# A fused conv, hashed attention and expert layer: even and odd tokens on separate array rows, a shared last hidden chunk, and every step written out in a new order

### What does this kernel compute?

```python
x = x + conv_block(group_norm(x))          # dynamic depthwise 3x3; its softmax over one element gives all-ones weights
t = to_tokens(x)                           # 32 x 256 tokens x 64
# attention on layer_norm(t)
x_ = layer_norm(x, norm1_g, norm1_b)
q = x_ @ q_w                               # 8 heads of 8
rotated = einsum('btf,fhi->bhti', x_, rotations[0]); rotated = concat([rotated, -rotated], -1)
one_hot = one_hot(argmax(rotated, -1), 8)  # 4 hashes x 8 buckets
pooled = einsum('bnf,bhni->bhif', x_, one_hot) / (sum_buckets + 1e-20)
kv = pooled.reshape(B, 32, 64) @ kv_w
attn = where(sumb >= 1, q @ k.T * scale, -max); out = softmax(attn) @ v
x = x + out
x = x + gelu(layer_norm(x, norm2_g, norm2_b) @ fc1_w + fc1_b) @ fc2_w + fc2_b
# experts on layer_norm(t): top 2 of 8, hidden width 682
h = silu(flat @ w1[e].T) * (flat @ w3[e].T)
y = h @ w2[e].T                            # summed over the two experts with their gates
```

### What does the change do?

Four things change together.

1. The last hidden chunk has 42 real columns. Its weights now hold both `w1` and `w3` on each half of the rows, at columns 0 and 64. Rows 0 to 63 take the first 128 tokens of the tile and rows 64 to 127 the last 128, so each matmul of this chunk streams 128 columns where it streamed 256. Its Silu and its product each become two instructions on 64 partitions, beside one of 128x256 for the other chunk of the pair (one of 128x512 for the pair before). In `down` the chunk pair goes as four matmuls of 128 columns where there were two of 256.
2. The first norm's output is turned as full 128x128 blocks, even tokens on partitions 0 to 63 and odd ones on 64 to 127. Rotation, queries and scores then run with 64 rows on either half. The biases, which had come through a 65th row, are added as ACT stores the results. The rotation comes out transposed and is turned back (one ACT store and two transposes more in the chain to the buckets). The mask of empty buckets is no longer an extra key row: an empty bucket takes the mean of all tokens as its key, and a count of zero as its weight in values and denominator.
3. The first two score pairs are issued together; row loads and weight loads of the expert tiles are separate steps.
4. The loops over iterations and bursts are gone on all five engines; each step is written out in one list for each engine, in another order and more finely interleaved. The tiles of each burst and what each buffer holds stay as they were. Of the five lists, a piece of TensorE's is shown.

```diff
...
-            def turn_n1(a, h):
-                if h == 0:
-                    pe.wait_ge(n1_ready, a + 1)
-                if a < MIX:
-                    wait(pe, n1t_ready, 2 * a + h)
-                else:
-                    pe.wait_ge(n1t_ready, 2 * a)
+            def turn_n1(a):
+                pe.wait_ge(n1_ready, a + 1)
+                wait(pe, n1t_ready, a)
+                if a >= MIX:
                     pe.wait_ge(ysum_ready, 2 * BURSTS[a, 1][1] - 2)
-                for j in range(4):
-                    last = turn(n1_bank(a, h)[0:C + 1, j * P:(j + 1) * P], n1[:, 4 * h + j, :], ident)
+                for q in range(NJ // 2):
+                    last = turn(bk0[:, q * P:(q + 1) * P], n1[:, 2 * q:2 * q + 2, :].rearrange("p a c -> p (a c)"), ident)
             def rotate(b):
-                pe.wait_ge(n1t_ready, 2 * b + 2)
+                pe.wait_ge(n1t_ready, b + 1)
+                wait(pe, ssub_ready, 4 * b)
+                for q in range(NJ // 2):
+                    for par in range(2):
+                        last = mm(bk12[q * M:(q + 1) * M, par, 0:P], half_of(par, q_rot_s)[:, C:C + M],
+                                  half_of(par, n1t)[:, q * P:(q + 1) * P], start=True, stop=True)
+                last.then_inc(rot_ready, 1)
+
+            def queries(b):
+                wait(pe, probt_ready, 4 * b)
+                for f in range(2):
+                    for par in range(2):
+                        of_f = half_of(par, n1t).rearrange("c (b f t) -> c b f t", b=2, f=2)[:, :, f, :]
+                        last = mm(bk34[f * C:(f + 1) * C, par, 0:2 * P].rearrange("c (b t) -> c b t", b=2),
+                                  half_of(par, q_rot_s)[:, 0:C], of_f, start=True, stop=True)
+                last.then_inc(q_ready, 1)
+
+            def turn_rotated(b):
+                pe.wait_ge(rott_ready, b + 1)
                 wait(pe, att_read, 2 * b)
-                often = rot_aug[:, :].unsqueeze(1).broadcast_to([C + 1, WIDE // M, M])
-                for j in range(NJ):
-                    last = mm(bk5[:, j * M:j * M + WIDE].rearrange("p (r m) -> p r m", m=M), n1t[:, j * P:(j + 1) * P],
-                              often, start=True, stop=True)
-                last.then_inc(rot_ready, 1)
-
-            def queries(b, h):
-                if h == 0:
-                    wait(pe, probt_ready, 4 * b)
-                mm(bk34[0:C + 1, h, :], q_aug[:, :], n1t[:, h * 512:(h + 1) * 512], start=True, stop=True)\
-                    .then_inc(q_ready, 1)
+                for par in range(2):
+                    last = turn(rot_ps[:, par * P:(par + 1) * P], rot_t[:, par, :], ident)
+                last.then_inc(rot_turned, 1)
...
             def bucket_sums(b):
                 pe.wait_ge(onehot_ready, b + 1)
-                oh_v = onehot[:, :, :].rearrange("p (j h) k -> p j (h k)", j=NJ)
-                for m in range(GB):
-                    for f in range(2):
-                        j = 4 * (m // 2) + 2 * f + m % 2
-                        last = mm(pool_ps[M * m:M * (m + 1), :], oh_v[:, j, :], n1[:, j, :],
-                                  start=f == 0, stop=f == 1)
+                oh_v = onehot[:, :, :].rearrange("p (r q h) k -> p r q (h k)", r=2, q=4)
+                for f in range(2):
+                    for m in range(GB):
+                        q = 2 * (m // 2) + f
+                        mm(total_ps[M * m:M * (m + 1), :], batch_mean, n1[:, 2 * q + m % 2, :],
+                           start=f == 0, stop=f == 1)
+                for f in range(2):
+                    for m in range(GB):
+                        q = 2 * (m // 2) + f
+                        j = 2 * q + m % 2
+                        last = mm(pool_ps[M * m:M * (m + 1), :].rearrange("p (a c) -> p a c", a=2),
+                                  oh_v[:, m % 2, q, :], n1[:, j:NJ + 1:NJ - j, :], start=f == 0, stop=f == 1)
                 last.then_inc(pool_ready, 1)
...
+            def score(b, p, par):
+                f, m = p % 2, 2 * (p // 2) + par
+                return mm(bk12[:, f, par * 256:(par + 1) * 256], half_of(f, qt)[:, par, (p // 2) * P:(p // 2 + 1) * P],
+                          half_of(f, kblk)[:, m, :, :].rearrange("c h m -> c (h m)"), start=True, stop=True)
+
+            def first_scores(b):
+                pe.wait_ge(kblk_ready, b + 1)
+                wait(pe, ssub_ready, 4 * b)
+                for p in range(2):
+                    score(b, p, 0)
+                for p in range(2):
+                    score(b, p, 1).then_inc(s_ready, 1)
+
             def scores(b, p):
-                if p == 0:
-                    pe.wait_ge(kblk_ready, b + 1)
-                wait(pe, ssub_ready, 4 * b + p - 1)
-                for bp in range(2):
-                    j, m = 2 * p + bp, 2 * (p // 2) + bp
-                    last = mm(bk12[:, p % 2, bp * 256:(bp + 1) * 256], qt[:, j * P:(j + 1) * P],
-                              kblk[:, m, :, :].rearrange("c h m -> c (h m)"), start=True, stop=True)
-                last.then_inc(s_ready, 1)
+                pe.wait_ge(ssub_ready, 4 * b + p - 1)
+                score(b, p, 0)
+                score(b, p, 1).then_inc(s_ready, 1)
...
+                for ch in ((1, 0) if q == NU - 1 else (0, 1)):
                     at = (2 * q + ch) * P
+                    short = 2 * q + ch == CH - 1
                     for half, bank in enumerate((h1_ps[q], h3_ps[q])):
                         part = slice(half * C, (half + 1) * C)
-                        last = mm(bank[:, ch * MT:(ch + 1) * MT], wbuf[part, t % W_SLOTS, at:at + P],
-                                  xs[part, t % 2, :], start=True, stop=True)
-                        if ch == 1:
+                        n = P if short else MT
+                        first = half * P if short else 0
+                        last = mm(bank[:, ch * MT:ch * MT + n], wbuf[part, t % W_SLOTS, at:at + P],
+                                  xs[part, t % 2, first:first + n], start=True, stop=True)
+                        if ch == (0 if q == NU - 1 else 1):
                             last.then_inc((h1_ready, h3_ready)[half], 1)
...
                 pe.wait_ge(unit_ready, NU * (t + 1))
-                for q in range(NU):
+                for q in range(NU - 1):
                     for ch in range(2):
                         at = W2_AT + (2 * q + ch) * C
-                        last = mm(y_bank(t)[ch * C:(ch + 1) * C, 0:MT], wbuf[:, t % W_SLOTS, at:at + C],
-                                  units[:, t % 2, q, ch * MT:(ch + 1) * MT], start=q == 0, stop=q == NU - 1)
+                        mm(y_bank(t)[ch * C:(ch + 1) * C, 0:MT], wbuf[:, t % W_SLOTS, at:at + C],
+                           units[:, t % 2, q, ch * MT:(ch + 1) * MT], start=q == 0, stop=False)
+                for ch in range(2):
+                    for half in range(2):
+                        at = W2_AT + (CH - 2 + ch * (1 + half)) * C
+                        first = MT if ch == 1 else half * P
+                        last = mm(y_bank(t)[half * C:(half + 1) * C, half * P:(half + 1) * P],
+                                  wbuf[:, t % W_SLOTS, at:at + C], units[:, t % 2, NU - 1, first:first + P],
+                                  start=False, stop=ch == 1)
                 last.then_inc(down_done, 1)
...
-            def burst(i, part):
-                first, end = BURSTS[i, part]
-                for t in range(first, end):
-                    for q in range(NU):
-                        up(t, q)
-                    if first < t and t + 1 < end:
-                        turn_rows(t + 1)
-                    if t > first + 1:
-                        turn_results(t - 2)
-                    if t > first:
-                        down(t - 1)
-                down(end - 1)
-                turn_results(end - 2)
-
...
-                run(c, places)
-                run(b, attend, 2)
-                turn_rows(BURSTS[i, 1][0])
-                turn_rows(BURSTS[i, 1][0] + 1)
-                run(b, attend, 3)
-                burst(i, 1)
...
+            turn_rows(13)
+            down(11)
+            up(12, 2)
+            up(13, 0)
+            up(13, 1)
+            turn_results(11)
+            up(13, 2)
+            pe.wait_ge(silu_ready, 41)
+            first_scores(5)
+            down(12)
+            down(13)
+            turn_results(12)
+            scores(5, 2)
+            turn_prob(5, 0)
+            scores(5, 3)
+            turn_wtok(4)
+            attend(5, 0)
+            router(4)
+            turn_rows(14)
+            turn_prob(5, 1)
+            turn_results(13)
+            turn_prob(5, 2)
+            up(14, 0)
+            turn_rows(15)
+            turn_prob(5, 3)
+            attend(5, 1)
+            convolution(6, 0)
+            places(4)
+            convolution(6, 1)
+            attend(5, 2)
+            attend(5, 3)
+            up(14, 1)
+            up(14, 2)
+            up(15, 0)
```

(192 more changed lines are left out.)

2562 lines of the change are left out of this document (2057 added, 505 removed).

### Where does the old version spend its time?

The page is one execution under the profiler, slowest core; times in us unless marked ns, Lnnn a source line. Parts: engine busy times, 40 slices in busy tenths (PEclk is TensorE's granted clock), DMA queues, the critical chain, the costliest instruction groups (busy, mean ns, idle before and its releaser), DMA issues.

```text
span 748.1 us, 13893 instructions
## 1 busy us (share of the span) xinstructions
PE 616.1 (82%) x4454; PEld 456.7 (61%) x4454; DVE 476.8 (64%) x1206; ACT 362.4 (48%) x710; POOL 366.5 (49%) x378
## 2 busy tenths in 40 slices
PE   1487789888488798799999999988987999999950
PEld 1465567766365665568666775756665677777730
DVE  2256677788337866578758876576666665555535
ACT  1142637374265555547457555644554555554420
POOL 2202241677604557764873468454755744443340
PEclk9998797979579899899999999999997999999985
DMA  2000000011225125152432426050632955554409
GB/s 78 14 15 0 15 1 16 19 47 64 73 83 158 57 86 160 37 166 73 138 124 85 130 69 188 15 165 32 188 107 76 242 176 167 155 166 153 156 12 331
DMA packets 46616, 75.49 MB, mean 101 GB/s; under 512 B 7488, under 2 KB 30048, under 8 KB 46544
## 3 DMA queue, kind: packets, MB, share of 16 engines
q1 hardware_dynamic: 35600, 57.67, 25.5%
q0 software_dynamic: 8640, 12.74, 5.0%
q10 hardware_dynamic: 2304, 4.20, 1.5%
HBM read 58.56 MB, written 16.47 MB: 100 GB/s over the span
## 4 chain that ended last, share of the span: by engine, by line
PE 46%; DVE 17%; POOL 14%; issue 13%; ACT 5%; DMA 3%; SPq 1%; POOLq 0%; ACTq 0%; DVEq 0%
PE bk L876 17%; PE bk L889 9%; POOL expert_rows L539 8%; PE bk L786 3%; DVE units L1558 3%; PE bk L831 2%; PE bk L681 2%; PE bk L751 2%; DMA srow<-expert_results 2%; PE bk L776 2%; DVE smax L1388 2%; POOL expert_results L547 2%; PE bk L896 1%; DVE ssub L1390 1%; PE bk L714 1%
## 5 line engine op out<-in xcount | busy, mean ns | idle before, releaser
L876 PE MATMUL bk<-xs,wbuf 64*128 64x256 f32 x1704 | 210.5, 392 | 8.2 <-DVE units L1558 4.3
L547 POOL DMA_INDIRECT expert_results<-yout,xin x142 | 140.5, 990 | 139.3 <-DVE yout L1569 105.1
L1558 DVE TENSOR_TENSOR units<-bk,silu 128x512 f32<-128x512 f32 x213 | 144.1, 688 | 88.5 <-ACT silu L1135 87.7
L876 PEld LDWEIGHTS bk<-xs,wbuf 64*128 64x128 f32 x1704 | 161.9, 190 | 53.9 <-issue 26.3
L539 POOL DMA_INDIRECT expert_rows<-srow,pos x128 | 129.2, 1009 | 69.7 <-issue 35.5
L1135 ACT ACTIVATE silu<-bk 128x512 f32<-128x512 f32 x213 | 124.9, 596 | 77.2 <-PE bk L876 77.0
L889 PE MATMUL bk<-units,wbuf 128*64 128x256 f32 x852 | 110.2, 395 | 3.8 <-DVE ysum L1565 3.5
L889 PEld LDWEIGHTS bk<-units,wbuf 128*64 128x64 f32 x852 | 55.9, 139 | 40.2 <-issue 12.5
L1129 ACT ACTIVATE ysb<-bk 128x256 f32<-128x256 f32 x71 | 27.2, 383 | 87.4 <-PE bk L889 87.4
L494 POOL TENSOR_TENSOR rr<-vare,c_mhalf 128x16 f32<-128x16 f32 x8 | 23.5, 2935 | 69.1 <-DVE vare L1338 69.1
L751 PE MATMUL bk<-vblk,prob_t 128*128 128x144 f32 x256 | 38.9, 303 | 5.6 <-ACT prob_t L1082 5.6
(11 more groups left out here) (192 smaller groups left out, 943.0 us busy)
## 6 DMA issues: line engine op xcount, KB each, us to landing
wbuf<-in_weights SPq DMA_DIRECT2D x71, 576.0 KB, 3.9
xin<-expert_rows SPq DMA_DIRECT2D x71, 130.0 KB, 3.2
expert_results<-yout,xin POOLq DMA_INDIRECT x142, 3.3
xg<-in_x SPq DMA_DIRECT2D x8, 256.0 KB, 2.7
expert_rows<-srow,pos POOLq DMA_INDIRECT x128
srow<-expert_results SPq DMA_DIRECT2D x8, 256.0 KB, 5.3
srow<-expert_results ACTq DMA_DIRECT2D x8, 256.0 KB, 6.2
out<-hid ACTq DMA_DIRECT2D x8, 256.0 KB, 5.8
```

The source lines that it names most:

```text
L547: g.indirect_dma_start(results[:, :], bass.IndirectOffsetOnAxis(ap=xin[:, t % X_SLOTS, h, ROW - 1:ROW].bitcast(U32), axis=0), yout[:, t % ...
L876: last = mm(bank[:, ch * MT:(ch + 1) * MT], wbuf[part, t % W_SLOTS, at:at + P], xs[part, t % 2, :], start=True, stop=True)
L1558: tt(units[:, t % 2, q, :], h3_ps[q], silu[:, q, :], ALU.mult).then_inc(unit_ready, 1)
```

### How fast was the old version?

| what | value |
|---|---|
| time, median of 3 runs | 749.79 us (746.35 to 750.69) |
| time of the profiled execution | 750.21 us |
| its span | 748.1 us, 13893 instructions |
| busy PE / PEld | 616.1 us (82%) / 456.7 us (61%) |
| busy DVE / ACT / POOL | 476.8 (64%) / 362.4 (48%) / 366.5 us (49%) |
| PE busy from 0 to 40 / 40 to 80 us | 14.51 / 28.75 us |
| PE busy from 160 to 210 us | 35.93 of 50 us, granted clock 0.74 |
| PE busy from 255 to 325 / 325 to 400 us | 61.07 of 70 / 69.70 of 75 us |
| PE busy from 400 to 470 / 470 to 530 / 530 to 600 us | 66.20 of 70 / 52.72 of 60 / 61.25 of 70 us |
| PE busy from 705 to 748 us | 15.34 of 43 us |
| Silu (ACT) / product (DVE) of one bank pair, 128x512 | 596 / 688 ns, 213 of each |

### Did it help?

New time over old: 0.9187, so faster.

The changed kernel takes 688.0 us, median of 4 runs (687.51 to 689.74), against 749.86 us (746.35 to 750.69) for the kernel before. The ratio is 0.9187, 95% interval 0.9154 to 0.9221: 62 us less by the medians, 61 us by the ratio. The forecast was 714 us with 692 to 739 us as the range; the direction was right, and the gain was larger than the range allowed. The profiled execution's span is 685.6 us.

What follows compares the result with a forecast made beforehand. TensorE was taken to bound the tiles-only stage, with chains between engines binding in the first 255 us. Tiles 5, later groups 13, early groups 5 and order 13 made 36 us off 749.8: 714 us, range 692 to 739 us.

Steps and rivals of the forecast that it cites:

- TensorE as the bound: Where only expert tiles run, TensorE was said to set the time, busy for all of 60 us.
- The 64-row halves: Scores and queries in the groups: each should halve, 3.4 us a group, giving 13 us and perhaps 5 us.
- the early groups: Four groups bound by chains between engines, in which halved scores and queries would give perhaps 5 us.
- nearly binds: About four groups' worth of scores and queries lying where TensorE almost sets the time, to give 13 us.
- The norm's turns: In the groups, fewer turns of the norm would pay for the turned rotation and the added bucket sums.
- The order: Finer interleaving would fill a third to a half of some 34 us of TensorE's gaps, 255 to 600 us: 13 us.
- The sum: Whole kernel: 5 + 13 + 5 + 13 = 36 us off 749.8, which gives 714 us.
- The short last chunk: In the expert tiles, some 0.05 to 0.1 us a tile on TensorE, 5 us over 71 tiles.
- The strongest way to slower: Short up matmuls free nothing, down costs 0.15 us more, tiles lose 0.25 us each, groups gain little: 760 us; slower 0.08.

### Why was the prediction right in direction and wrong in size?

The main cause of the outcome is that order and steps multiply each other. With the new steps in the old order the kernel took 754.0 us, 0.7% slower than the 749.4 us of the kernel before in that comparison. With the old steps in the new order it took 727.0 us. With both it takes 688.0 us. In the old order the time that the new steps took off TensorE came back as waits: with the 64-row halves alone TensorE's busy time up to the first result scatter fell by 11.2 us, and its idle time there rose by 9.0 us. In the new order the idle time there did not rise (61.5 and 61.9 us): 24.9 us less of busy time made that stretch 24.5 us shorter, the largest single part of the gain. Behind it, up to the last router step (from there on only tiles are left), the new order cut TensorE's idle time from 39.4 to 14.5 us, and there 11.0 us of work taken off were 9.2 us of time. Read from the kernel with old steps in the new order, the 64-row halves brought 35 us (uncertain by some 5 us) and the short last chunk 4.0 us.

- **Direction, and TensorE as the bound: right.** The kernel is 62 us faster. Where only tiles are left TensorE is busy all the time in both kernels (60 of 60 us before, 45 of 45 us after).
- **The 64-row halves: the term that was mis-sized most, above all in the early groups.** The prediction took 3.4 us off each group for scores and queries, counted four groups where TensorE "nearly binds" for 13 us, and gave the early four, "bound by chains", perhaps 5 us: 18 us. Measured in the new order: 35 us. The step that failed is the 5 us for the early groups: the stretch up to the first result scatter shrank from 234.4 to 209.9 us, 24.5 us. Not all of that need reach the end: with the old order put back in the start alone, the first result scatter came 23.4 us later and the kernel took 16.1 us more. The later ones came to 9.2 us where 13 us were foretold. The work was mis-sized too, in three ways. Scores and queries went from 55.9 to 33.0 us, 2.9 us a group and not 3.4: queries fell from 19.2 to 5.8 us, under a third and not a half, but scores only from 36.7 to 27.2 us. The norm's turns were taken to pay for the added work and the old rotation was left out; turns and rotation together went from 29.0 to 13.0 us, 2.0 us a group, and the bucket sums took back 0.8 us of it. And over the kernel the halves took 35.9 us of busy time off TensorE in the new order, 4.5 us a group, of which 31.0 us are in the lines of the changed steps and the rest in steps that were not changed. The Trainium skill, page "TensorEngine Tiling (Array Packing)", section "Theoretical Speedup", gives up to a factor of two for each dimension of at most 64; the queries are small in both and the scores in one. The trace agrees with the bound: queries became 3.3 times faster in busy time, scores 1.35 times.
- **What the early groups' 24.5 us are made of: shown in part.** With queries and scores issued twice the new kernel got 18.8 us more of TensorE's work and became 12.6 us slower; issued three times, 56.5 us more and 45.8 us slower. By these rates 35.9 us are worth 27.7 us of the 35. Up to the first result scatter alone, 25.5 us of added work cost 16.0 us, which prices the halves' 24.9 us there at 15.6 us. With the rotation issued late in the list the kernel took 692.2 us, too close to 688.0 us to explain the rest.
- **The order: mechanism right, size too small.** The prediction had finer interleaving fill a third to a half of 34 us of gaps, 13 us. With the steps of before the new order brought 22.4 us (15 to 25 us). Between the first result scatter and the last router step it filled 24.9 of 39.4 us of gaps, nearly two thirds, and from 210 to 255 us, ahead of the gaps that the prediction counted, TensorE's busy time rose from 36.5 to 43.8 us. The start did not get shorter by it (235.1 and 234.4 us), and TensorE's busy time did not fall (616.1 and 619.4 us), so the gain is filled idle time and not clock.
- **The sum took the terms as independent.** They are not: the halves alone, in the old order, took 11.8 us off TensorE's busy time and the kernel took 752.6 us against 749.6 us. In TensorE's old list a step close behind the queries waits for DVE's channel variance, and its wait between 60 and 205 us rose from 4.1 us to 16.1 us with the new steps. "The early four, bound by chains, give perhaps 5" held only for that order; with both, the first result scatter moved from 235.1 to 210.2 us, while new steps alone and new order alone left it at 234.2 and 234.4 us.
- **The short last chunk: 5 us foretold, 4.0 us measured, a near hit by luck.** The prediction held that four short matmul records of `up` would be bound by weight loads of 95 ns and save only 0.1 us in each of 71 tiles. They save 0.21 us: from start to start `up` takes 2.58 us in place of 2.79, and a tile 4.62 in place of 4.82. But only in the last 31 tiles: with the full chunk in the first 40 the kernel takes 688.1 us, the same. Two errors cancel. In the old order the chunk alone even cost some 3.5 us. That `down` would neither gain nor lose was right: 1.44 and 1.45 us.
- **The strongest way to slower** (short matmuls free nothing, eight short records of `down` cost 0.15 us more, 760 us): no part of it is seen in the tiles. What it named in general, that split Silus and products hold things up, fits what the chunk does in the old order, where TensorE's idle time between the first result scatter and the last router step rose from 39.4 to 50.7 us, and there it costs only some 3.5 us.

What stays open: about 9 of the 24.5 us by which the halves shorten the start in the new order, and why they take more than twice as much busy time off TensorE there as in the old order; why the short chunk brings nothing while the groups' stages run between the tiles (longer Silu and product chains are a guess, not shown); and how much of the order's worth belongs to any one engine's list, since no run exchanged a single list.

### What carries over to other kernels?

Do not price work taken off an engine apart from the order that surrounds it: take the same steps in the old order as one run and the old steps in the new order as another, for in a kernel of five in-order lists the saved time turns into the next wait unless the list offers something else to do there. To learn what an engine's microsecond is worth, give it work back in doses and read the slope, stretch by stretch between landmarks of the program: a total that fits can hide a stretch that does not. For a small saving in each of many tiles, read the period of one tile from start to start in the timeline, not busy time over count.

### What did the runs show of the hardware?

Halving the moving columns of four of the 24 records of `up` shortened it from 2.79 to 2.58 us, with weight loads of 190 ns each as before. The number of weight loads did not matter in the pair that ends `down`: eight records of 128 columns took 0.53 us, and two of 256 beside four of 128 took 0.53 us too. A record of queries (64 rows, 64 columns of the array) lasts 433 ns, but 64 of them fill only 5.8 us of busy time, 91 ns each, as several run at once; records of scores (64 rows, 128 columns) fill 27.2 us / 128 = 212 ns each. With the same lists in the start, the first result scatter of three kernels began at 210.2, 212.6 and 213.0 us, with a granted clock up to it of 0.79, 0.77 and 0.77; a difference of 2 to 3 us between two kernels can be that alone.
